# Values' matmuls of two attention steps issued as a pair, projections spread among the row maxima, routing weights of the second chunk read as rows

## The diff under test

The values of steps n-2 and n-1 are multiplied together, in every even step n, and the probabilities get a third buffer; slots that would have come at that place move to the end of the step. The projections of group 1 move between the maxima of the prelude and those of group 2 ahead of the first step; the modulation matmuls sit at other maxima, and seven dummy matmuls (`keep_clock`) are added. In the second chunk of experts the routing matmul is dropped: the routing weights go to DRAM once, and rows of them are read back by broadcasting DMAs into three SBUF buffers, from which VectorE multiplies. The stacks are put together by 12 transfers a group instead of 24. At the start the order of the loads changes: the second half of `x` goes to the SP queue, the larger part of `wmod` waits for the `up` weights.

```diff
-VALUES_AT = 1
+AFTER = {1: [("values", 0)], 7: [("project", 1, 0)], 11: [("project", 1, 1)], 15: [("values", 1), ("project", 2, 0),
+                                                                             ("project", 2, 1)],
+         31: [("project", 3, 0), ("project", 3, 1)]}
+AHEAD = 3
+BESIDE = (2, 4, 5, 6, 8, 9, 10, 12, 13, 14)
...
+        def probs(n, i):
+
+            if n % 3 < 2:
+                return in_shared[:, n % 3, i, :]
+            return (in_xh if i < 2 else in_wgu)[:, i % 2, :]
...
-        ROW0 = slots.index(("project", 1, 0))
-        BEFORE = slots.index(("project", 2, 0))
+            slots += AFTER.get(m, [])
+        ROW0 = slots.index(("values", 1))
+        BEFORE = slots.index(("maximum", UNITS))
...
-            return range(taken(n * HG + i), taken(n * HG + i + 1))
+            lo, hi = n * HG + i, n * HG + i + 1
+            if n and n % 2 == 0 and i >= 2:
+                lo, hi = (lo, lo) if i == 2 else (lo - 1, hi)
+            return range(taken(lo), taken(hi))
...
-            sp.wait_ge(ld_x[NC - 1], 16)
+            sp.dma_start(x[:, CT:NT, :], a["x"][CH:S, :].rearrange("(n p) d -> p n d", p=P)).then_inc(ld_x[1], 16)
+            sp.wait_ge(ld_up, 3 * 16)
             sp.dma_start(wmod[:, 0, :, 2 * D:6 * D], a["wmod0"][:, :, 2 * D:6 * D]).then_inc(ld_mod[1], 16)
...
+            def load_stack(g, k):
+
+                for i in range(HG):
+                    sp.dma_start(stacks[k * QK:(k + 1) * QK, g, :, i, :],
+                                 key_and_query(g, i, k)).then_inc(stack_ld[g], 16)
...
+            sp.wait_ge(wT_ready, NC)
+            sp.dma_start(routing_d, wT).then_inc(st_routing, 16)
+            sp.wait_ge(st_routing, 16)
+            sp.wait_ge(moe[0]["wb_ready"], NF0)
+            for j in range(NF0):
+                if j >= AHEAD:
+                    sp.wait_ge(moe[0]["wgu_done"], NF0 + j - AHEAD + 1)
+                e0, e1 = j * P // I0, (j * P + P - 1) // I0
+                cut = e1 * I0 - j * P
+                for p0, p1, e in ((0, cut, e0), (cut, P, e1)):
+                    sp.dma_start(wbc[p0:p1, j % AHEAD, :],
+                                 routing_d[e:e + 1, :].to_broadcast([p1 - p0, CH])).then_inc(ld_wbc[j % AHEAD], 16)
...
-                if n >= 2:
-                    act.wait_ge(pv_done, n - 1)
+                if n >= 3:
+                    act.wait_ge(pv_done, n - 2)
...
+                if slots[e] == ("project", 0, 1):
+                    keep_clock(up16[0][:, 0, :], 2, 4)
...
+                if slots[e] == ("project", 2, 1):
+                    keep_clock(up16[0][:, 0, :], 3, 3)
...
-                    if i == 2 and n:
+                    if i == 2 and n and n % 2 == 0:
+                        values(n - 2)
                         values(n - 1)
...
                 def routing(c, j):
 
+                    if c:
+                        return
...
-                        v.tensor_tensor(wgu[:, e, 0:w], bank[5][:, 0:w], gu[:, e, 0:w],
+                        v.tensor_tensor(wgu[:, e, 0:w], weight, gu[:, e, 0:w],
                                         ALU.mult).then_inc(s["wgu_done"], 1)
```

More of the change, by code:

```diff
@@ L96, in build @@
         ones = part(O_ST + 57344 + 4096, P)
-        wopad = part(O_ACT + 8192, G * D).rearrange("p (g n) -> p g n", g=G)
+        wopad = part(O_HT, G * D).rearrange("p (g n) -> p g n", g=G)
         mod_row = part(O_XH, 3 * CH)[0:1]
@@ L123, in build @@
         lat16 = part(O_ACT, 2 * 2 * 2 * CH, F16)[0:LK].rearrange("p (c s h t) -> p c s h t", c=2, s=2, h=2)
-        probs = shared[:, :].rearrange("p (r i t) -> p r i t", r=2, i=HG)
+        in_shared = shared[:, :].rearrange("p (r i t) -> p r i t", r=2, i=HG)
+        in_xh, in_wgu = (part(off, 2 * CH).rearrange("p (i t) -> p i t", i=2) for off in
+                         (O_XH + CT * D * 4, O_ACT + 8192))
+        def probs(n, i):
+            if n % 3 < 2:
+                return in_shared[:, n % 3, i, :]
+            return (in_xh if i < 2 else in_wgu)[:, i % 2, :]
         hhi = part(O_ACT, KT * S, F16).rearrange("p (k t) -> p k t", k=KT)
@@ L146, in build @@
         w3T = wt_place[0:3 * E0, 0:S // 2].bitcast(BF16)
-        onehot = sb("onehot", [3 * E0, E0 * I0 // 2 + E1 * P // 2])
+        wT = wt_place[0:E0, 0:CH]
+        routing_d = nc.dram_tensor("routing_d", (E0, CH), F32).ap()
+        onehot = sb("onehot", [P, E0 * I0 // 2 + E1 * P // 2])
+        wbc = onehot[:, 0:E0 * I0 // 2].rearrange("p (a t) -> p a t", a=AHEAD)
+        onehot = onehot[0:3 * E0]
         pick0 = onehot[:, 0:E0 * I0 // 2].bitcast(BF16)
@@ L192, in key_pair, with key_and_query @@
             return keys, place.rearrange("p (t d) -> p t d", t=2)
+        def key_and_query(g, i, k):
+            a16 = arena[i * QK:(i + 1) * QK, :].bitcast(F16)
+            key = O_SRCK // 2 + (2 * g + (0, 1, 0)[k]) * S
+            apart = O_CTX // 2 + (2 * g + (1, 1, 0)[k]) * S - key
+            return a16[:, key:key + 2 * apart].rearrange("p (o n) -> p o n", o=2)[:, :, 0:S]
         def ctx_cols(g, lo, n):
@@ L202, in build @@
         ld_onehot = sem("ld_onehot")
+        st_routing, ld_wbc = sem("st_routing"), [sem(f"ld_wbc{k}") for k in range(AHEAD)]
         ld_mod = [sem(f"ld_mod{l}") for l in range(3)]
@@ L290, in pair @@
             return psum[:, (4 + 2 * (e % 2)) * 512:(6 + 2 * (e % 2)) * 512]
-        LOADS = 2 * 3 * HG * 16
+        LOADS = 3 * HG * 16
         RECIP_AT, SPREAD0, OUT0, SD0, TR0, LOGITS0, EXP0, WT0 = 104, 50, 52, 55, 57, 59, 60, 62
@@ L306, in _ @@
             sp.dma_start(wmod[:, 0, :, 0:2 * D], a["wmod0"][:, :, 0:2 * D]).then_inc(ld_mod[0], 16)
-            sp.wait_ge(ld_x[NC - 1], 16)
+            sp.dma_start(x[:, CT:NT, :], a["x"][CH:S, :].rearrange("(n p) d -> p n d", p=P)).then_inc(ld_x[1], 16)
+            sp.wait_ge(ld_up, 3 * 16)
             sp.dma_start(wmod[:, 0, :, 2 * D:6 * D], a["wmod0"][:, :, 2 * D:6 * D]).then_inc(ld_mod[1], 16)
             sp.dma_start(wmod[:, 1], a["wmod1"]).then_inc(ld_mod[2], 16)
[L311 to L324, removed]
+            for dst, src in ((bd[:, :], a["bd"]), (bd8[:, :], a["bd8"])):
+                sp.dma_start(dst, src).then_inc(ld_const, 16)
+            def load_stack(g, k):
+                for i in range(HG):
+                    sp.dma_start(stacks[k * QK:(k + 1) * QK, g, :, i, :],
+                                 key_and_query(g, i, k)).then_inc(stack_ld[g], 16)
             def load_sums(c):
@@ L346, in _ @@
                 load_stack(g, 1)
+                load_stack(g, 2)
                 if g == 0:
@@ L351, in _ @@
                                  mod_row).then_inc(ld_modcols, 16)
[L352 to L359, removed]
+            load_sums(0)
+            load_reciprocals(0)
             load_sums(1)
@@ L374, in _ @@
             v = nc.gpsimd
-            for dst, src in ((wd[:, :, :], a["wd"]), (b81[0:LK, :], a["b81"]), (pe81, a["pe81"])):
+            v.memset(vals[:, :, :], 1.0).then_inc(pool_init, 1)
+            pool.wait_ge(ld_x[0], 16)
+            for dst, src in ((wd[:, :, :], a["wd"]), (b81[0:LK, :], a["b81"])):
                 pool.dma_start(dst, src).then_inc(ld_wd, 16)
+            pool.wait_ge(ld_x[1], 16)
+            pool.dma_start(pe81, a["pe81"]).then_inc(ld_wd, 16)
             for dst, src in ((up32[0], a["wuq"]), (up32[1], a["wuk"]), (up32[2], a["wuv"])):
@@ L386, in _ @@
                 v.tensor_tensor(up16[k][:, 1, :], up32[k], up16[k][:, 0, :], ALU.subtract).then_inc(up_split, 1)
-            v.memset(vals[:, :, :], 1.0).then_inc(pool_init, 1)
-            pool.wait_ge(pool_init, 1)
             pool.dma_start(kst[96:97, 0:2, :, :].rearrange("o g i t -> o g (i t)"),
@@ L471, in _ @@
         def _(act):
[L472 to L476, removed]
+            act.dma_start(x[:, 0:CT, :], a["x"][0:CH, :].rearrange("(n p) d -> p n d", p=P)).then_inc(ld_x[0], 16)
             act.dma_start(ident[:, :], a["ident"]).then_inc(ld_ident, 16)
-            load_x(1)
-            for dst, src in ((bd[:, :], a["bd"]), (bd8[:, :], a["bd8"])):
-                act.dma_start(dst, src).then_inc(ld_const, 16)
             act.wait_ge(ld_c, 16)
@@ L553, in max_row @@
                                      ACT.Copy).then_inc(mT_ready, 1)
+                q, g = divmod(h, G)
+                act.wait_ge(mT_ready, h + 1)
+                act.dma_start(qst[96:97, g, :, q * CH:(q + 1) * CH], mT).then_inc(mrow_ld, 16)
             def copy_context(h):
@@ L568, in router_out @@
                 act.wait_ge(wtr_done, n + 1)
+                if n == 1:
+                    act.wait_ge(moe[0]["wb_ready"], NF0)
+                    nc.scalar.activation(wT, bank[7][0:E0, 0:CH], ACT.Copy).then_inc(wT_ready, 1)
+                    return
+                if n == 2:
+                    act.wait_ge(st_routing, 16)
                 nc.scalar.activation(w3T[0:3 * n_exp, lo:lo + nt * P],
@@ L573, in _ @@
                 empty_slot(e)
-                if slots[e] == ("values", 0):
```

(44 more changed lines are left out.)

## The computation

```python
# layer 0, attention
k = concat([heads(c_kv @ W_UK + b_UK), k_r])        # 32 channels for each head
q = concat([heads(c_q @ W_UQ + b_UQ), q_r])
attn = softmax(einsum('bhsd,bhtd->bhst', q, k) / sqrt(16))
x = x + ga * (einsum('bhst,bhtd->bhsd', attn, v_c) @ W_O + b_O)
# layer 0, experts
g = silu(einsum('th,ehi->eti', xt, w_gate)); u = einsum('th,ehi->eti', xt, w_up)
y = einsum('eti,eih->eth', g * u, w_down)
x = x + gb * einsum('eth,te->th', y, full_w)        # full_w: top 8 of 32, normalised
```

## The kernel as it stood

| | |
|---|---|
| time, median of 3 runs | 586.22 us (580.67 to 590.69) |
| the profiled execution | 590.75 us, span of its slowest core (core 0) 588.7 us |
| spans of the cores | 573.6 (core 7) to 588.7 us (core 0) |
| mean granted TensorE clock | 0.920 on core 0, 0.938 to 0.961 on the others |
| PE (TensorE) busy, core 0 | 545.8 us, 93% |
| DVE (VectorE) | 372.7 us, 63% |
| ACT (ScalarE) | 268.1 us, 46% |
| POOL (GpSimd) | 168.8 us, 29% |
| the chain that ended last | PE 76%, DVE 15%, DMA 3%, issue 3%, ACT 2% |

### Its profile

How to read it: one execution, slowest core, us unless ns; L and a number is a source line. 1 busy time by engine, 2 the same in 40 slices (tenths; PEclk the granted TensorE clock), 3 DMA queues, 4 the chain that set the end, 5 groups by cost and what they waited for, 6 DMA issues and landing times.

```text
span 588.7 us, 7896 instructions; the slowest of 8 cores (573.6 to 588.7 us)
## 1 busy us (share of the span) xinstructions
PE 545.8 (93%) x2955; PEld 245.7 (42%) x2955; DVE 372.7 (63%) x604; ACT 268.1 (46%) x483; POOL 168.8 (29%) x295
## 2 busy tenths in 40 slices
PE   6779899999999999997888999998999999988796
PEld 4321311222222222252234566664566555654574
DVE  3578567488988999733354546849666446466644
ACT  2332444577777777858732214342243234222432
POOL 3400960000000026577689005998000000020000
PEclk8778555599999999998998999999999999999899
DMA  7522177040000003142313100332000000010000
GB/s 181 179 47 65 36 183 195 7 97 6 0 2 1 3 1 108 25 118 77 108 56 112 56 0 3 106 111 68 1 1 0 2 1 1 1 28 0 2 1 18
DMA packets 12613, 29.53 MB, mean 50 GB/s; under 512 B 3950, under 2 KB 5710, under 8 KB 12348
## 3 DMA queue, kind: packets, MB, share of 16 engines
q0 software_dynamic: 3584, 17.29, 9.6%
q1 hardware_dynamic: 7504, 10.57, 7.0%
q10 hardware_dynamic: 1488, 1.18, 0.8%
HBM read 22.33 MB, written 0.26 MB: 38 GB/s over the span
## 4 chain that ended last, share of the span: by engine, by line
PE 76%; DVE 15%; DMA 3%; issue 3%; ACT 2%; SPq 0%; ACTq 0%; DVEq 0%
PE psum L979 21%; PE psum L837 11%; PE psum L823 11%; PE psum L1050 10%; PE psum L751 7%; DVE mpart L1180 3%; PE psum L715 3%; PE psum L847 2%; DMA x<-in_x 2%; PE psum L933 2%; PE psum L1000 2%; PE psum L706 1%; DVE arena L1142 1%; PE psum L731 1%; PE psum L700 1%
## 5 line engine op out<-in xcount | busy, mean ns | idle before, releaser
L1180 DVE TENSOR_REDUCE mpart<-psum 128x2 f16<-128x1024 f32 x128 | 151.5, 1220 | 32.8 <-PE psum L751 32.0
L594 ACT ACTIVATE shared<-psum 128x512 f32<-128x512 f32 x256 | 138.7, 599 | 63.1 <-PE psum L823 60.4
L979 PE MATMUL psum<-arena 128*128 128x512 f16 (+1 forms) x720 | 155.0, 361 | 3.0 <-DVE shared L1410 1.6
L1410 DVE TENSOR_TENSOR shared<-psum,shared 128x512 f32<-128x512 f32 (+1 forms) x56 | 36.5, 652 | 104.1 <-PE psum L979 100.8
L640 ACT ACTIVATE shared<-psum 128x512 f32<-128x512 f32 (+1 forms) x60 | 33.3, 554 | 149.3 <-PE psum L979 148.9
L823 PE MATMUL psum<-arena 97*128 97x512 f16 x256 | 93.6, 416 | 4.4 <-ACT shared L594 3.1
L439 POOL CAST arena<-stage 128x256 f16<-128x256 f32 x114 | 43.9, 431 | 186.2 <-PE psum L837 152.2
L979 PEld LDWEIGHTS psum<-arena 128*128 128x128 f16 x720 | 70.3, 99 | 64.1 <-issue 2.8
L1050 PE MATMUL psum<-arena,shared 128*128 128x256 f16 x648 | 81.4, 274 | 0.9 <-DVE shared L1338 0.9
L443 POOL TENSOR_TENSOR arena<-stage,arena 128x256 f16<-128x256 f32 x114 | 75.7, 694 | 1.6
L837 PE MATMUL psum<-shared,arena 128*32 128x512 f32 x512 | 75.2, 662 | 0.9 <-ACT shared L594 0.7
(11 more groups left out here) (163 smaller groups left out, 418.3 us busy)
## 6 DMA issues: line engine op xcount, KB each, us to landing
stage<-in_w_moe POOLq DMA_DIRECT2D x19, 768.0 KB, 4.9
arena<-arena SPq DMA_DIRECT2D x96, 64.0 KB, 2.0
arena<-in_wmod SPq DMA_DIRECT2D x1, 1536.0 KB, 9.5
x<-in_x ACTq DMA_DIRECT2D x2, 512.0 KB, 7.9
arena<-in_wmod SPq DMA_DIRECT2D x1, 1024.0 KB, 5.5
onehot<-in_onehot POOLq DMA_DIRECT2D x1, 768.0 KB, 8.6
arena<-in_wmod SPq DMA_DIRECT2D x1, 512.0 KB, 8.9
arena<-in_wopad POOLq DMA_DIRECT2D x1, 512.0 KB, 4.8
```

The lines of the kernel that those rows point to most:

```text
L594: nc.scalar.activation(probs[:, r % 2, i, :], bank[score_slot(h, r, i) % 3], ACT.Exp, scale=DH ** -0.5).then_inc(exp_done, 1)
L979: ins = mm(bank[b][:, 0:w], W[:, j, wh, o:o + P], h[:, k, cols], start=(n == 0), stop=(n == len(terms) - 1))
L1180: v.tensor_reduce(mpart[:, h % 2, kh, t * HG + 2 * j:t * HG + 2 * j + 2], ps.rearrange("p (o s) -> p o s", o=2), AX.X, ALU.max).then_inc(m ...
L1410: v.tensor_tensor(gu[:, e, 0:w], bank[4][:, 0:w], sil[:, e, 0:w], ALU.mult).then_inc(s["u_read"], 1)
```

## Forecast, written ahead of the run

The prediction took TensorE to bound every stretch the change touches, and its granted clock to bound TensorE. It summed 586 - 13 - 4 - 5 + 2 - 2 = 564 us and predicted 563 us, between 547 and 578.

## Timing with the edit

The edit cost 0.73% of the run time.

The changed kernel takes 588.85 us (median of 15 runs, 586.88 to 597.84); the kernel before took 589.52 us (580.67 to 599.04) in the same runs. The ratio of after to before is 1.0073, with a 95% interval of 1.0039 to 1.0108: within 1% of the kernel before, on the slow side, where 563 us was forecast. The profiled execution took 589.9 us, its cores 576.5 to 587.7 us.

What follows compares the result with a forecast made beforehand.

Steps and rivals of the forecast that it cites:

- pairing saves about one change of kind a step, 4 us: Attention: pairing saves one change between kinds of matmul, about 0.10 us, a step over some 45 TensorE-bound steps: 4 us.
- a cap on the gain: Attention: VectorE's maxima were to cap the saving from pairing at a little more than 4 us.
- about 13 us back from the slow stretch: Slow-clock stretch, 90 to 120 us on core 0: moved projections and dummy matmuls shorten it, about 13 us.
- Dropping the routing matmul: Experts: the dropped routing matmul frees TensorE for 0.22 us, 24 times: 5 us gained.
- 2 us of stall: Between the expert chunks: the routing weights' way through DRAM may stall about 2 us once.
- The new order of loads: Start of the kernel: the changed order of loads may bring 2 us.
- The way named for the other side: Prelude: late `wmod` idles TensorE, half clock lasts one more stretch, costing 12.5 us and ending near 590 us.

## Review

### Why the prediction was wrong

**The main cause.** Multiplying the values of two steps as a pair made the attention 20.6 us longer in the median of the eight cores (213.9 to 234.5 us), which took back the 9.6 us that the prelude gained and the 6.9 us of the experts. With the pairing alone put into the kernel before, the time rose from 588.05 to 604.79 us (ratio 1.0305, 1.023 to 1.038). With the pairing alone undone in the changed kernel, the ratio to the kernel before went from 1.0073 to 0.9867 (a loose value, 0.9736 to 0.9997), and core 5's attention from 231.8 to 205.6 us.

**The step that failed: "pairing saves about one change of kind a step, 4 us".** The saving is real and small: a single values group with its change takes 1.00 us, two apart 2.00 us, the pair 1.86 us, so 0.07 us a step. What the step overlooked is that TensorE alone supplies VectorE with maxima. VectorE was busy for 71 of 80 us, and there are just two buffers of maxima. While the pair and the scores at either side of it run, 2.7 us in the timeline, VectorE gets none, and stands still for 1.26 us; the maxima it misses are then due between the other scores, at 1.22 us each, and TensorE waits for them. The prediction named VectorE's maxima as a cap on the gain; at that load they were the resource that the pair stalls. On core 2, whose mean clock is 0.92 in both kernels, TensorE is busy for the same 206 us of the attention and idle for 22.8 instead of 8.8 us, so that the added waits alone cover the 13.4 us by which it is longer, VectorE's waits for maxima growing from 21.1 to 42.1 us. With the pair kept and VectorE made faster, by reading half of each maximum's columns, 14.4 us came back on core 5, of the 26.2 us that undoing the pair brought.

**The step on the clock: "about 13 us back from the slow stretch".** Core 0 ran at half clock there, and the forecast was that projections between the maxima and a few dummy matmuls just ahead would shorten this. The slow stretch did get shorter at the place foreseen: core 0 was granted 0.50 from 70 to 90 us and 0.52 from 90 to 120 us, and is granted 0.67 and 0.89 now. But it is granted less later, 0.91 instead of 1.00 from 120 to 200 us, and its mean over the attention is 0.87 instead of 0.88. The prediction took the later stretches as safe. It also counted the gain on core 0 alone: the next slowest core of that profile spanned 579.5 us against core 0's 588.7, so that curing core 0 by itself could shorten the kernel by 9.2 us at most.

With the pairing undone the step comes out on some cores and not on the slowest. Core 5 is then granted 0.94 from 70 to 90 us and 1.00 from 90 to 120, where the kernel before had 0.50 and 0.92, and its attention is 7.6 us shorter than there. Core 2, the slowest of that profile, is granted 0.50, 0.66 and, from 120 to 160 us, 0.81, and its attention takes 229.5 us. So that kernel still took about 580 us. Of the miss of 26 us (588.85 against 563) the pair thus explains about half, the 9 us down to 580 and the 4 us forecast; the other 13 us are as much as this gain, which the slowest core did not win.

In the changed kernel TensorE's waits often come in clusters around the pair. A fall of the clock in the timeline of core 0, TensorE alone (start, duration, instruction, wait before it):

```profile
144.77 0.39 PE L783 MATMUL psum<-arena 32*128 32x512 f16 x2 [0.36 <-DVE mpart L1222]
145.09 0.61 PE L855 MATMUL psum<-arena 97*128 97x512 f16 x2
145.90 0.39 PE L783 MATMUL psum<-arena 32*128 32x512 f16 x2 [0.20 <-DVE mpart L1222]
146.22 0.61 PE L855 MATMUL psum<-arena 97*128 97x512 f16 x2
147.24 0.39 PE L783 MATMUL psum<-arena 32*128 32x512 f16 x2 [0.41 <-DVE mpart L1222]
147.56 0.39 PE L855 MATMUL psum<-arena 97*128 97x512 f16 x1
147.88 1.92 PE L869 MATMUL psum<-arena 128*32 128x512 f32 x8
149.56 1.94 PE L869 MATMUL psum<-shared,arena 128*32 128x512 f32 x8
151.43 0.39 PE L855 MATMUL psum<-arena 97*128 97x512 f16 x1
...
154.44 0.39 PE L855 MATMUL psum<-arena 97*128 97x512 f16 x1 [0.81 <-ACT arena L626]
154.76 0.61 PE L783 MATMUL psum<-arena 32*128 32x512 f16 x2
```

Three waits for VectorE stand between 144 and 148 us, and the pair behind them runs at half clock, 1.2 GHz: its two groups take 3.55 us (151.43 - 147.88) instead of 1.86. The Trainium skill, "TensorE: Matmul & The Clock Gate", section "HAM oscillation — how this bites in real kernels", describes a kernel whose waits for DMA between groups of matmuls, 3 to 5 us each, bring the clock down again and again. The trace agrees that the clock falls repeatedly, with less than 1.00 in 120 to 200 us on seven of eight cores, but no wait of TensorE in that stretch of core 0 is longer than 0.81 us, far shorter than the waits of the Trainium skill's kernel. What exactly triggers a fall is not settled. The next one on core 0, half clock from 154.8 to 161.5 us, follows one wait of 0.81 us for ScalarE and no cluster, and two waits for VectorE at 164 to 166 us were followed by a pair at full clock. With an extra reduction of 256 columns slowing VectorE in the kernel before, TensorE was idle as long from 120 to 200 us (74 of 80 us busy) at a clock of 0.98 to 1.00, but from 220 to 240 us five cores fell to 0.71 to 0.85.

**Right, the experts, but too small.** Dropping the routing matmul was put at 5 us less 2 us of stall. A block of the second chunk fell from 4.12 to 3.90 us, 0.22 us as forecast, 5.3 us for 24. The way through DRAM did make VectorE wait once, for 2.25 us, but TensorE shows no wait there: the 2 us of stall did not arise. The stretch from the first to the last expert matmul fell by 6.9 us; where the other 1.6 us come from was not traced.

**Right, the start, but too small.** The new order of loads was put at 2 us. The first projection starts at 26.2 instead of 31.8 us on core 0, 5.6 us earlier, and the whole prelude is 9.6 us shorter in the median, though the projections of one more group lie in it. No run separates the order of loads from the other changes of the prelude.

**The way named for the other side did not happen.** A late `wmod` was to hold up the modulation matmuls; on core 0 they start at 35.1 us, where they started at 43.6. The result ended on that side by another way, the attention's.

**What is open.** With halved reductions the paired attention of core 5 is still 11.8 us longer than the unpaired one with full reductions, at a mean clock of 0.94 against 0.97. The traces give 9.7 us of this as idle time of TensorE: its waits for exponentials are 8.7 instead of 3.2 us, and its waits for transfers into the scores' operands 5.5 instead of 0.6 us, one of them 4.9 us at 87 us. The exponentials speak for a second cost of the pair, the transfers for an attention that now runs ahead of them; no run separates the two.

### What to carry to other kernels

Two engines that are busy 99% and 88% of the time and are joined by two buffers are held together by the order in which the work is interleaved. Before grouping like work on the first to save changeovers, compare the group's length with the work that the second has in its buffers: here 2.7 us, the pair's 1.9 and the scores at either side of it, against at most 2.4 us of work in two buffers. This comparison is read from one kernel and was not tried with a shorter group. And a gain in one stage should be read in that stage: the median prelude and experts had won 16 us, which the total hid.

### What the runs showed of the hardware that was not expected

The granted clock of a stretch is not set by TensorE's idle time alone. From 120 to 200 us, with TensorE busy for some 74 of 80 us in both, it was 0.98 to 1.00 where a slower VectorE spread the waits over all maxima, and 0.91 to 0.96 on seven cores (1.00 on one) with the pairs. This is no rule for spread waits: from 220 to 240 us the kernel with the slower VectorE was granted 0.71 to 0.85 on five cores, on core 5 behind a single wait of 1.80 us, and ran at half clock for 13 us from there.

The half clock can also last while TensorE's records leave no gap. A stretch of the kernel before on core 0: its length, busy time of TensorE, its weight loads, VectorE, ScalarE and GpSimd, then the granted clock, the share of the DMA engines and GB/s.

```profile
70.00:90.00 20.00, 20.00 (x60) 4.21 (x58) 11.95 (x12) 10.61 (x21) 12.90 (x15) 0.50 0.72 177
```

TensorE is busy for 20 of 20 us at 0.50, that is 1.2 GHz. Core 7 left the same state by about 85 us and core 0 only near 118 us, under the same program; its attention took 210.6 us, core 0's 224.4.
